# State recurrence: DVE's B row from an SBUF copy instead of TensorE's PSUM row, and a third bank for decays

**Profile.** The page is one execution under the profiler, slowest core; times in us unless marked ns, Lnnn a source line. Parts: engine busy times, 40 slices in busy tenths (PEclk is TensorE's granted clock), DMA queues, the critical chain, the costliest instruction groups (busy, mean ns, idle before and its releaser), DMA issues.

```text
span 587.3 us, 8785 instructions; the slowest of 8 cores (580.8 to 587.3 us)
## 1 busy us (share of the span) xinstructions
PE 544.1 (93%) x3006; PEld 429.8 (73%) x3006; DVE 420.7 (72%) x670; ACT 344.9 (59%) x666; POOL 363.2 (62%) x252
## 2 busy tenths in 40 slices
PE   5698989999798998978899998989999999999997
PEld 3255644434487897867688887868999999999996
DVE  1967999898579787974888878955556555655554
ACT  3677786676366564554676776745454555545451
POOL 1409998998245454434485958516767676776761
PEclk7957999999999999998999999999999999999999
DMA  6433343142345887660125232124545554655540
GB/s 201 163 46 74 88 132 111 54 152 56 80 174 156 247 228 239 212 218 10 68 77 180 72 139 104 41 73 135 188 157 203 184 195 160 214 181 174 185 144 36
DMA packets 26732, 81.46 MB, mean 139 GB/s; under 512 B 3537, under 2 KB 5729, under 8 KB 26562
## 3 DMA queue, kind: packets, MB, share of 16 engines
q1 hardware_dynamic: 25952, 80.74, 42.8%
q10 hardware_dynamic: 738, 0.18, 0.2%
HBM read 79.74 MB, written 1.16 MB: 138 GB/s over the span
## 4 chain that ended last, share of the span: by engine, by line
PE 44%; DVE 6%; issue 3%; ACT 2%; POOL 1%; DVEq 0%; ACTq 0%
PE bank L262 42%; PE bank L649 1%; DVE nb L1253 1%; DVE p_lo L1295 1%; DVE arena L1264 1%; DVE ssq_q L1230 0%; POOL f_lo L1369 0%; ACT p_hi L975 0%; POOL f_lo L1361 0%; DVE arena L1034 0%; DVE rr L1260 0%; DVE arena L1239 0%; PE bank L501 0%; DVE bn L1027 0%; ACT q_scale L935 0%
## 5 line engine op out<-in xcount | busy, mean ns | idle before, releaser
L1369 POOL TENSOR_TENSOR f_lo<-f_raw,f_hi 128x512 fp32r<-128x512 f32 x122 | 180.6, 1500 | 116.5 <-ACT f_hi L744 116.5
L262 PE MATMUL bank<-xn_hi,f_hi 128*128 128x256 f32 x480 | 135.9, 283 | 4.6 <-DVE xn_lo L1039 3.4
L262 PE MATMUL bank<-xn_lo,f_hi 128*128 128x256 f32 x480 | 135.8, 283 | 0.0
L262 PE MATMUL bank<-xn_hi,f_lo 128*128 128x256 f32 x480 | 135.8, 283 | 0.0
L262 PE MATMUL bank<-b_hi,k_parts 128*128 128x512 f32 x304 | 107.3, 394 | 5.8 <-DVE k_parts L1171 5.2
L1023 DVE TENSOR_TENSOR b_lo<-arena,b_hi 128x512 fp32r<-128x512 f32 x76 | 81.6, 1074 | 41.2 <-ACT b_hi L750 40.9
L262 PEld LDWEIGHTS bank<-xn_hi,f_hi 128*128 128x128 f32 x480 | 91.8, 191 | 9.1 <-DVE xn_lo L1039 3.9
L262 PEld LDWEIGHTS bank<-xn_lo,f_hi 128*128 128x128 f32 x480 | 91.8, 191 | 2.8
L262 PEld LDWEIGHTS bank<-xn_hi,f_lo 128*128 128x128 f32 x480 | 91.8, 191 | 0.0
L744 ACT ACTIVATE f_hi<-f_raw 128x1024 fp32r<-128x1024 f32 x73 | 76.5, 1053 | 6.5 <-DMA f_raw<-w_fc 6.3
L1130 DVE TENSOR_TENSOR_SCAN arena<-bank,arena 128x512 f32<-128x512 f32 x64 | 73.1, 1204 | 6.7 <-ACT bank L871 6.2
(11 more groups left out here) (196 smaller groups left out, 1064.3 us busy)
## 6 DMA issues: line engine op xcount, KB each, us to landing
arena<-w_back SPq DMA_DIRECT2D x46, 512.0 KB, 4.4
f_raw<-w_gu SPq DMA_DIRECT2D x44, 512.0 KB, 3.3
f_raw<-w_fc SPq DMA_DIRECT2D x16, 512.0 KB, 6.9
f_raw<-w_kv SPq DMA_DIRECT2D x8, 512.0 KB, 6.5
arena<-rk_dram SPq DMA_DIRECT2D x8, 512.0 KB, 7.8
f_raw<-w_q SPq DMA_DIRECT2D x8, 512.0 KB, 4.3
arena<-bc_dram SPq DMA_DIRECT2D x15, 256.0 KB, 3.8
arena<-bc_dram SPq DMA_DIRECT2D x16, 128.0 KB, 3.6
```

Of the source, the lines that this page charges most:

```text
L262: ins = pe.matmul(out, w, m, start=first and n == 0, stop=last and n == len(terms) - 1)
L1369: ins = pool.tensor_tensor(lo[:, n], f_raw[:, i % RAWS, n], hi[:, n].bitcast(F32), ALU.subtract)
```

**Starting point.**

| what | value |
|---|---|
| device time, two runs | 588.31 and 613.57 us (median 600.94) |
| profiled execution: time, span of its slowest core | 589.33 us, 587.3 us |
| spans of the eight cores | 580.8 to 587.3 us |
| recurrence on DVE, first product to last scan | 48.63 to 147.32 us |
| 48.60 to 100.00 us: busy PE / DVE / ACT / POOL | 46.27 / 49.14 / 38.29 / 49.50 us |
| 100.00 to 147.30 us: busy PE / DVE / ACT / POOL | 46.74 / 42.88 / 31.69 / 43.69 us |
| B row on TensorE, two matmuls, mean of each | 494 and 391 ns |

**Computes.**

```python
x_dbl = einsum('ke,bel->bkl', x_proj_w, u)
dt_lo, Bm, Cm = x_dbl[:, :DR], x_dbl[:, DR:DR + DS], x_dbl[:, DR + DS:]
delta = softplus(einsum('er,brl->bel', dt_proj_w, dt_lo) + dt_proj_b)
A = -exp(A_log)
def step(state, xs):                       # over positions
    dA = exp(d_t[..., None] * A)
    state = state * dA + (d_t * u_t)[..., None] * B_t[:, None, :]
    y_t = einsum('ben,bn->be', state, C_t)
# y + D * u, then y * silu(z); then x + tanh(g) * y, a routed FFN,
# cross attention with 16 heads, and a routed mixture of 16 experts
```

**Change tried.** DVE's product takes the B row from the SBUF copy that GpSimd reads too. TensorE's B-row matmuls, ScalarE's two roundings for them and GpSimd's rest go. The bank that held the row becomes a third one for decays. The DMA now spreads row 0 as well, a row's place is written again only after DVE's product and GpSimd's have read it, and the issue of row n+3 stands behind the C row and the weight loads of its step. Temporaries of the softplus move to free the place of row 0.

```diff
-Y_BANK, B_BANK, DA_BANK, DA_BANKS = 0, 2, 3, 2
+Y_BANK, DA_BANK, DA_BANKS = 0, 2, 3
...
             def input_row(n):
                 j = n % 2
-                if n >= 2 and pool_tiles(n - 2):
-                    sp.wait_ge(s_inp, pool_inputs(n - 2))
+                if n >= 2:
+                    sp.wait_ge(s_in, n - 1)
+                    if pool_tiles(n - 2):
+                        sp.wait_ge(s_inp, pool_inputs(n - 2))
                 sp.dma_start(unit(BB + j), bc_dram[0, n:n + 1, :].to_broadcast([P, T])).then_inc(s_bb[j], 16)
...
-            input_row(1)
             for n in range(2):
+                input_row(n)
                 output_row(n)
...
-            sp.wait_ge(s_du, KD)
-            input_row(2)
             for n in range(NS):
-                if n + 3 < NS:
-                    input_row(n + 3)
+                if n == 0:
+                    input_row(2)
                 if 1 <= n < NS - 1:
                     output_row(n + 1)
...
+                if n + 3 < NS:
+                    input_row(n + 3)
...
-            def b_row(n):
-                column = slice(RANK + 1 + n, RANK + 2 + n)
-                if n == 0:
-                    pe.wait_ge(s_rl, B_BANK + 1)
-                    pe.matmul(bank[B_BANK][:], ident[0:XD, column].to_broadcast([XD, P]), xdb, start=True, stop=True).then_inc(s_br, 1)
-                else:
-                    pe.wait_ge(s_in, n)
...
-                    pe.matmul(bank[B_BANK][:], row, xdb_hi, start=True, stop=False)
-                    pe.matmul(bank[B_BANK][:], row, xdb_lo, start=False, stop=True).then_inc(s_br, 1)
...
-            act.wait_ge(s_xds, 1)
-            act.activation(xdb_hi, xdb, ACT.Copy).then_inc(s_xdh, 1)
-            act.activation(ident_r[:], ident[:], ACT.Copy).then_inc(s_idr, 1)
...
                 k = KD - pool_tiles(n)
                 j = n % 2
-                dve.wait_ge(s_br, n + 1)
+                dve.wait_ge(s_bb[j], 16 * (n // 2 + 1))
                 if n >= 2:
                     dve.wait_ge(s_prod, (n - 1) * PAIRS)
-                rows = bank[B_BANK][:].unsqueeze(1).broadcast_to([P, k, T])
+                rows = unit(BB + j).unsqueeze(1).broadcast_to([P, k, T])
                 dve.tensor_tensor(units(STATE + KD * j, k), units(DU, k), rows, ALU.mult).then_inc(s_in, 1)
...
-            pool.wait_ge(s_xdh, 1)
-            pool.tensor_tensor(xdb_lo, xdb, xdb_hi.bitcast(F32), ALU.subtract).then_inc(s_xdl, 1)
```

More of the change, by code:

```diff
@@ L83 @@
 PAIRS = KD // PAIR
-X_NAT, IN_W, CTX_RAW, XPAD, X_DBL, LOG_TEMPS, Z_GATE, DIAG = STATE, DELTA, BB, DA, DA + 5, (18, 21, 8, 24), 11, KSQ
+X_NAT, IN_W, CTX_RAW, XPAD, X_DBL, Z_GATE, DIAG = STATE, DELTA, BB, DA, DA + 5, 11, KSQ
+LOG_TEMPS = ((18, 19, 20), (21, 22, 23), (8, 9, 10), (24, 25, 11))
 IDX, WTS, MATCH, WSEL, LEAKY, BRAW, RW, XN, WBC, YG = 0, 2, 4, 6, 7, 8, 14, 19, 23, 26
@@ L133, in build_stack @@
         e_col = sb("e_col", [MOE_E, 1])
-        ident_r = sb("ident_r", [P, P], F32R)
         first_b = sb("first_b", [P, KD])
@@ L163, in build_stack @@
         xdb = arena[0:XD, X_DBL, :]
-        xdb_hi, xdb_lo = k_parts[0:XD, 0, :], k_parts[0:XD, 1, :]
         def unit(n):
@@ L213, in build_stack @@
         s_dl = sem("step_sizes")
-        s_dd, s_br = sem("d_times_u"), sem("b_row_broadcast")
-        s_xdh, s_xdl, s_idr = sem("x_dbl_high"), sem("x_dbl_low"), sem("ident_rounded")
+        s_dd = sem("d_times_u")
         s_rl = sem("relu_and_log")
@@ L553, in sum_states @@
                         .then_inc(s_yacc, 1)
-            b_row(0)
             kv_units(range(3, BEFORE_SCAN))
             for n in range(NS):
-                if n + 1 < NS:
-                    b_row(n + 1)
                 kv_units(step_units[n])
@@ L819, in _ @@
                     act.wait_ge(s_dt, m + 1)
-                    act.activation(unit(temps[m]), bank[m][:], ACT.Abs).then_inc(s_v, 1)
+                    act.activation(unit(temps[m][0]), bank[m][:], ACT.Abs).then_inc(s_v, 1)
                 for m in tiles:
-                    e = unit(temps[m])
+                    e = unit(temps[m][0])
                     act.wait_ge(s_v, m + 1)
@@ L828, in _ @@
                         act.wait_ge(s_dl, m - 1)
-                    act.activation(bank[C_BANKS[m % 2]][:], unit(temps[m]), ACT.Identity, bias=one).then_inc(s_w, 1)
+                    act.activation(bank[C_BANKS[m % 2]][:], unit(temps[m][0]), ACT.Identity, bias=one).then_inc(s_w, 1)
                 for m in tiles:
-                    act.activation(unit(temps[m] + 1), unit(temps[m]), ACT.Ln, bias=one).then_inc(s_lw, 1)
+                    act.activation(unit(temps[m][1]), unit(temps[m][0]), ACT.Ln, bias=one).then_inc(s_lw, 1)
                 for m in tiles:
                     act.wait_ge(s_lw, m + 1)
-                    act.activation(unit(temps[m] + 2), unit(temps[m] + 1), ACT.Exp, scale=-1.0).then_inc(s_inv, 1)
+                    act.activation(unit(temps[m][2]), unit(temps[m][1]), ACT.Exp, scale=-1.0).then_inc(s_inv, 1)
             front_high(2)
@@ L1080, in relu_and_log @@
                 dve.wait_ge(s_lw, m + 1)
-                dve.scalar_tensor_tensor(unit(DELTA + m), bank[m][:], 0.0, unit(temps[m] + 1), ALU.max, ALU.add).then_inc(s_rl, 1)
+                dve.scalar_tensor_tensor(unit(DELTA + m), bank[m][:], 0.0, unit(temps[m][1]), ALU.max, ALU.add).then_inc(s_rl, 1)
             def rounding_rest(m):
@@ L1085, in rounding_rest @@
                 dve.wait_ge(s_w, m + 1)
-                dve.scalar_tensor_tensor(rest[:], rest[:], 1.0, unit(temps[m]), ALU.subtract, ALU.subtract).then_inc(s_c, 1)
+                dve.scalar_tensor_tensor(rest[:], rest[:], 1.0, unit(temps[m][0]), ALU.subtract, ALU.subtract).then_inc(s_c, 1)
             def rest_over_it(m):
@@ L1091, in rest_over_it @@
                 dve.wait_ge(s_inv, m + 1)
-                dve.tensor_tensor(rest[:], rest[:], unit(temps[m] + 2), ALU.mult).then_inc(s_cr, 1)
+                dve.tensor_tensor(rest[:], rest[:], unit(temps[m][2]), ALU.mult).then_inc(s_cr, 1)
             def step_size(m):
@@ L1391, in scan_inputs @@
                 j = n % 2
-                pool.wait_ge(s_bb[j], 16 * sum(pool_tiles(i) > 0 for i in range(j, n + 1, 2)))
+                pool.wait_ge(s_bb[j], 16 * (n // 2 + 1))
                 if n >= 2:
```

**Estimate beforehand.** DVE was taken to set the recurrence's pace, GpSimd almost as full: +19.5 us for fifteen products, some +2.3 us for the first, -6 us of decay waits, net about +16 us on 589.3 us; 604 us predicted, range 595 to 614.

**Effect.** New time over old: 1.0223, so slower.

| | before | after |
|---|---|---|
| median device time | 588.89 us | 601.93 us |
| profiled execution, span of the slowest core | 589.33 us, 587.3 us | 603.14 us, 601.1 us |
| recurrence on DVE, first product to last scan | 98.69 us | 106.64 us |
| last scan to the last product with the gate | 3.32 us | 7.12 us |

The changed kernel is slower: ratio 1.0223, 95% interval 1.0204 to 1.0242, +13.0 us. Two of the eight executions before (613.57 and 634.96 us) ran in a slower state with a lower clock on some cores, and the ratio leaves them out. The last two lines of the table are of the slowest core; over all eight cores the recurrence took 97.0 to 98.7 us before and 106.6 to 106.8 us after, and the stretch behind it 3.3 us before and 5.7 to 7.1 us after.

A forecast was written before the change was run, and what follows sets the result against it.

The forecast's parts named there:

- Main cause: State recurrence: DVE's product, with both operands in SBUF, is slowed by GpSimd working on SBUF; 1.20 us becomes about 2.5 us.
- The other way that the forecast had named: Recurrence: product with broadcast row stays near 1.2 us, decay waits go, GpSimd's load binds; about 586 us; no separate chance.
- DVE's price: Recurrence on DVE: fifteen products go from 1.20 to about 2.5 us each, +19.5 us.
- The first product's share: Start of DVE's recurrence: the first product, 2.29 us before, gains some 2.3 us more.
- GpSimd's price: Recurrence on GpSimd: its own loss, some 0.4 us a step, fits in DVE's longer step.
- The decay waits: Recurrence on DVE: 6.2 us standing still for decays, nearly all covered after the change, -6 us.
- TensorE's row matmuls: Recurrence on TensorE: B rows end no DVE wait; removing about 0.9 us a step brings nothing by itself.
- The sum: Whole kernel: longer DVE products against vanished waits for decays, net about +16 us on the profiled execution's 589.3 us.
- the tail: Behind the recurrence: everything after the scan moves with it; no extra time was forecast there.

**Why the prediction held in time and direction, and which of its steps missed.**

The forecast was 604 us and slower by over 2%; the kernel took 601.93 us, 2.2% slower.

- **Main cause: held.** DVE's product with both operands in SBUF collides with GpSimd's work on SBUF. With the operand put back in PSUM (in a bank that nobody filled) and all else of the change but the third bank kept, the kernel took 583.55 us; with the SBUF operand, 601.64 us: 18.1 us for the operand. With TensorE's row kept, the operand alone moved 588.24 us to 604.31 us. The Trainium skill says it in "SBUF — State Buffer", section "Who interferes with whom": "A DVE instruction with two SBUF inputs contends with a GpSimd instruction that reads SBUF". The trace agrees: 1.20 us became up to 2.50 us, and GpSimd's pair of products 3.49 us instead of 2.51 us. The other way that the forecast had named, no collision and about 586 us, did not come; one part of it did, as GpSimd's load became the limit.

- **Size of DVE's price: mis-sized.** The forecast took every one of fifteen products from 1.20 to 2.5 us, +19.5 us, because one difference on DVE had doubled beside GpSimd, from 0.68 to 1.38 us. The product waits instead until GpSimd's current instruction is over: it costs 1.1 to 1.2 us plus what is left of that instruction. Measured were 1.20 to 2.50 us, 1.90 on average, so 15 x 0.70 = 10.5 us. The very row that the forecast scaled fits this: the GpSimd instruction under way when that difference began ended 0.84 us later, the difference 0.54 us after that, and GpSimd's next instruction took 1.75 us instead of 1.28. The first product's share was right: 2.29 to 4.45 us.

- **GpSimd's price: mis-sized, and not free.** The forecast gave it 0.4 us a step that would fit in. It was about 1 us for each of DVE's fifteen products, whether DVE waited or not, and 2 us for the first: 15.7 us over its products with C and its input products, and one turn of 1 us more on another instruction. GpSimd had paused for only 5.5 us in the recurrence, so it became the engine that sets the pace and the end, which the forecast had left with DVE. On the slowest core its last product with C ended 3.7 us after DVE's last scan (156.11 and 159.82 us), 1.3 us before the change. With about 8 us of GpSimd's other work left out, the changed kernel took 592.43 us.

- **The decay waits: gone as forecast, but for another reason.** DVE's scans read decays that ScalarE makes. The forecast gave DVE's 6.2 us of waits for them to the third bank and to DVE's longer steps, and called TensorE's row matmuls worthless. With two banks the changed kernel took 601.64 us, so the bank brings nothing. DVE's longer steps cover the waits only in part: with TensorE's rows kept and the operand in SBUF, 1.7 to 3.4 us of them remained. With the rows out, the operand in PSUM and two banks, DVE's steps were as short as before, its idle time ahead of the scans was 0.5 us and the kernel took 583.55 us, 4.7 us under the kernel before. So it is TensorE's rows that cost the waits. The waits point to ScalarE as the link, which no run isolates: in the recurrence before, it waited 9.8 us for TensorE ahead of its copies of keys, and the decays stood behind these copies; with the rows out it waited 0.7 us:

```profile
ACT arena L761 <- PE bank L489: 9.8, 13, 2.3
```

```profile
ACT arena L744 <- PE bank L489: 0.7, 3, 0.2
```

Both lines are of the waits of ScalarE (total us, times, longest): the first of the kernel before from 49 to 147 us, the second with PSUM operand and no rows from 49 to 143 us.

- **The sum.** On the slowest cores the recurrence grew by 7.95 us: first product +2.2, fifteen products +10.5, waits ahead of the scans -6.1 (6.7 to 0.6), waits of the products for GpSimd +0.9, together +7.5. Behind it came +3.8 us. Of these 2.4 us are GpSimd's later end: on the cores with full clock that stretch grew from 3.3 to 5.7 us, and GpSimd's last product with C from 1.3 to 3.7 us after the scan. The other 1.4 us go with a fallen clock in that stretch (0.53 on the slowest core). The rest of the span's growth of 13.8 us, 2.0 us, lies ahead of the recurrence and after the last product with the gate, where the cores of one kernel differ by more. So it is in part luck that the forecast's +16 us came near +13.0 us: DVE's price was put 9 us too high, and the tail, 3.8 us, at nothing.

**What to carry to other kernels.**

Ahead of moving an operand from PSUM to SBUF on DVE, count both engines: beside a GpSimd stream on SBUF, each such DVE instruction takes nearly its own duration out of GpSimd's time (1.0 us for 1.2 us here), even when DVE's record looks undisturbed, and DVE waits for the rest of GpSimd's instruction. An operand in PSUM, even one that TensorE has to fill, kept the two apart; here that was worth 16 to 18 us. Matmuls that end no wait of the slowest engine can still cost time, here 4.7 us, probably through what stands behind them in another queue: follow the queue one engine further before calling them free.

**What the runs showed of the hardware.**

- DVE's product with both operands in SBUF and GpSimd's instructions on SBUF exclude each other for whole instructions, and the wait stands in the record as duration, not as idle time (2.50 us for a product that needs 1.20). The Trainium skill, "SBUF — State Buffer", section "SBUF: two separate sides", has it that the shared pair is held for the whole instruction; the durations agree to about 0.1 us (1.42 us of GpSimd's instruction left, and 2.50 us measured where 1.42 + 1.20 would be 2.62).
- The turn does not always change after one instruction. With TensorE's rows kept, one product took 7.79 us, over the rest of one GpSimd instruction and four more. The Trainium skill, in the same page's section "Summary: rules for kernel authors", has the second to issue blocked until the first finishes; here the measurement goes further, and why is open.
- The scan, which reads decays from PSUM and states from SBUF, never met this: 1204 ns on average in the kernels before and after, with GpSimd busy for nearly all of the recurrence (93.2 of 98.7 us before, 79.28 of 80 us of a stretch after).
- The granted clock from 60 to 140 us lay between 0.79 and 0.98 on the cores of the changed kernel, and the recurrence took 106.6 to 106.8 us on all of them. It showed only behind it: from the last scan to the last product with the gate the cores took 5.7 to 5.9 us with a clock of 0.8 or more in that stretch, 6.5 us with 0.62, and 7.1 us with 0.53 and 0.55, which is close to the lower of the clock's two levels (1.2 GHz).
